# Operand tiles cleared by GpSimd in unit 1's pair stages, and unread bf16 products in the first four slots

## The diff under test

The four constant fills of one unit's operands move from unit 1's step 2 (`ROOT_1`) to its step 12 (`PAIR_0`), in the same layer, behind a wait for the two halves of that unit's `q_own`. GpSimd also writes a new bf16 tile `warm` from weights. In slots 0 to 3, after each of the four head groups, TensorE forms two products of a 128x128 and a 128x256 piece of `warm` into the bank that later takes the products with V; nothing reads them.

```diff
+FILL = 2
...
+        warm = sb("warm", [P, P + L], BF16)
...
+            def fill(n):
+
+                for _ in range(n):
+                    nc.tensor.matmul(PV_BANK[:, 0:L], warm[:, 0:P], warm[:, P:], start=True, stop=True)
...
                     if u == 0:
+                        pe.wait_ge(warm_set, 1)
                         pe.wait_ge(av_ready, 1)
...
                         if i < SLOTS:
                             a_half(i, f, half)
+                    if T < 0:
+                        fill(FILL)
...
                 if what == "retention":
                     retention(*at)
-                    if tuple(at) == (1, 0, ROOT_1):
-                        set_ones(0)
-                    if tuple(at) == (1, 1, ROOT_1):
-                        set_ones(1)
+                    for l in range(LAYERS):
+                        if tuple(at) == (1, l, PAIR_0):
+                            pool.wait_ge(even_done, pass_no(1, l))
+                            pool.wait_ge(odd_done, pass_no(1, l))
+                            set_ones(l)
+                    if tuple(at) == (1, 0, PAIR_0):
+                        pool.wait_ge(loaded[2], 16)
+                        nc.gpsimd.tensor_copy(warm[:], w["w1"][:, 0, 0:P + L]).then_inc(warm_set, 1)
```

More of the change, by code:

```diff
@@ L296, in build @@
             "o_mm o_res resb_done f1_mm gelu_done f2_mm f_res x_summed")
-        an_var, an_root, xh_done, x_turn, hT_done = sems("an_var an_root xh_done x_turn hT_done")
+        an_var, an_root, xh_done, x_turn, hT_done, warm_set = sems("an_var an_root xh_done x_turn hT_done warm_set")
         qk_mm = sems("aq_mm ak_mm")
```

## The computation

```python
# x is 32 sequences of 256 tokens of 128 values
# block 1: two layers of retention (8 heads of 16) with a gate and a feed-forward of 512
for i in range(2):
    h = layernorm(X, ln1)
    Q, K, V = xpos(h @ Wq), xpos(h @ Wk), h @ Wv
    Y = ((Q @ K.T) * D) @ V                 # D: decay, causal
    Y = (silu(h @ W_G) * groupnorm(Y)) @ W_O + X
    X = gelu(layernorm(Y, ln2) @ ffn_w1 + b1) @ ffn_w2 + b2 + Y
x = layernorm(x + X)
# block 2: attention (32 heads of 4), then one expert of width 512 per group of rows
xn = layernorm(x, ln_g, ln_b)
p = softmax(q(xn) @ k(xn).T / 2)
o = (p @ v(xn)) @ wo + x
y = gelu(o @ w1[e] + b1[e]) @ w2[e] + b2[e]
out = layernorm(x + y)
```

## Where the time went without the edit

| what | us |
|---|---|
| median of 3 runs | 310.69 (308.17 to 311.97) |
| the profiled execution's own time | 311.79 |
| its span (slowest core, core 0) | 310.0 |
| spans of the eight cores | 303.2 to 310.0 |
| TensorE busy (PE) | 240.4, 78% |
| VectorE busy (DVE) | 193.3, 62% |
| ScalarE busy (ACT) | 132.6, 43% |
| GpSimd busy (POOL) | 72.6, 23% |

### Its profile

How to read it: one execution, slowest core, us unless ns; L and a number is a source line. 1 busy time by engine, 2 the same in 40 slices (tenths; PEclk the granted TensorE clock), 3 DMA queues, 4 the chain that set the end, 5 groups by cost and what they waited for, 6 DMA issues and landing times.

```text
span 310.0 us, 5265 instructions; the slowest of 8 cores (303.2 to 310.0 us)
## 1 busy us (share of the span) xinstructions
PE 240.4 (78%) x2072; PEld 144.4 (47%) x2072; DVE 193.3 (62%) x399; ACT 132.6 (43%) x246; POOL 72.6 (23%) x123
## 2 busy tenths in 40 slices
PE   0748999488782999938794789888878887888891
PEld 0325678356541568725672323344434443433591
DVE  1496774654359487475334698688788879740125
ACT  1112204333212120614164336578587768666740
POOL 4590000312187000034235221112122112110003
PEclk9996999869977799978799855599999999999997
DMA  7920000000000000000007730000000000000001
GB/s 150 290 104 0 2 1 2 0 0 2 0 0 1 0 2 2 1 0 2 0 0 158 164 85 2 3 0 2 2 2 1 2 2 2 0 2 2 0 2 69
DMA packets 4776, 8.22 MB, mean 27 GB/s; under 512 B 528, under 2 KB 3856, under 8 KB 4624
## 3 DMA queue, kind: packets, MB, share of 16 engines
q1 hardware_dynamic: 4032, 7.23, 8.5%
q10 hardware_dynamic: 720, 0.66, 1.0%
HBM read 4.21 MB, written 0.52 MB: 15 GB/s over the span
## 4 chain that ended last, share of the span: by engine, by line
PE 57%; DVE 22%; issue 8%; ACT 6%; POOL 2%; DMA 2%; ACTq 1%; POOLq 0%; DVEq 0%; SPq 0%
PE bank L634 10%; PE bank L616 8%; DVE mx L1095 6%; PE bank L479 6%; PE bank L444 5%; PE bank L432 5%; DVE xh L182 4%; PE bank L543 4%; ACT prob_a L838 3%; PE bank L676 2%; PE bank L536 2%; PE bank L461 2%; PE bank L466 2%; DMA pack<-first 2%; PE bank L574 2%
## 5 line engine op out<-in xcount | busy, mean ns | idle before, releaser
L1095 DVE TENSOR_REDUCE mx<-bank 128x2 f32<-128x512 f32 x128 | 80.0, 684 | 16.4 <-PE bank L598 15.1
L838 ACT ACTIVATE prob_a<-bank 128x512 f32<-128x512 f32 x128 | 69.5, 605 | 28.7 <-PE bank L616 28.6
L616 PE MATMUL bank<-q_less,k_rows 32*128 32x256 bf16 x256 | 35.1, 288 | 12.2 <-DVE mx L1095 9.0
L598 PE MATMUL bank<-k_rows,q_rows 32*128 32x256 bf16 x256 | 41.9, 295 | 2.5 <-DVE mx L1095 2.5
L634 PE MATMUL bank<-prob_a,v_ones 128*32 128x256 f32 x512 | 36.9, 408 | 0.7 <-ACT prob_a L838 0.7
L461 PE MATMUL bank<-pack,xh 128*128 128x128 f32 x40 | 9.2, 373 | 30.1 <-DVE xh L182 30.1
L1048 DVE TENSOR_TENSOR scratch<-bank,pack 128x512 f32<-128x512 f32 x32 | 20.2, 684 | 13.0 <-PE bank L432 12.8
L616 PEld LDWEIGHTS bank<-q_less,k_rows 32*128 32x128 bf16 x256 | 10.6, 93 | 37.1 <-ACT prob_a L838 25.1
L174 POOL TENSOR_TENSOR var<-mv,eps 128x4 f32<-128x4 f32 x10 | 2.0, 199 | 105.4 <-DVE mv L167 105.4
L479 PE MATMUL bank<-hT,pack 128*128 128x512 f32 x32 | 22.8, 866 | 2.7 <-ACT hT L758 2.7
L950 POOL CAST m_part<-mx 128x16 bf16<-128x16 f32 x16 | 4.0, 253 | 78.9 <-DVE mx L1095 78.9
(11 more groups left out here) (115 smaller groups left out, 374.0 us busy)
## 6 DMA issues: line engine op xcount, KB each, us to landing
q_rows<-part_a SPq DMA_DIRECT2D x12, 128.0 KB, 2.4
pack<-third SPq DMA_DIRECT2D x1, 1286.0 KB, 14.1
pack<-second SPq DMA_DIRECT2D x1, 901.0 KB, 10.4
k_rows<-part_a SPq DMA_DIRECT2D x7, 128.0 KB, 2.5
pack<-fourth SPq DMA_DIRECT2D x1, 835.0 KB, 15.6
k_rows<-part_a ACTq DMA_DIRECT2D x5, 128.0 KB, 4.2
pack<-first SPq DMA_DIRECT2D x1, 580.0 KB, 6.4
x<-x SPq DMA_DIRECT2D x2, 256.0 KB, 5.6
```

The costliest lines, as they stand in the source:

```text
L598: m = nc.tensor.matmul(A_BANK[(a * QUADS + j) % 3][:, i * L:(i + 1) * L], q_rows[u][rows_of(j), t, q0:q0 + P], k_rows[u][rows_of(j), t, s ...
L616: m = nc.tensor.matmul(B_BANK[place["exp", T, f] % RING][:, i * L:(i + 1) * L], k_rows[u][rows_of(j), t, k0:k0 + P], q_less[T // MT % 2][r ...
L838: nc.scalar.activation(prob_a[T % 2][:, b_head(f)].rearrange("p k q -> p (k q)"), B_BANK[place["exp", T, f] % RING][:], ACT.Exp, scale=AE ...
L1095: nc.vector.tensor_reduce(mx[a // TILES][:, :, a % TILES, j], A_BANK[(a * QUADS + j) % 3][:].rearrange("p (q k) -> p q k", q=2), AX.X, ALU.max
```

## Timing with the edit

New time over old: 0.9587, so faster.

The changed kernel took 307.48 us at the median of four executions (297.17 to 316.03), and 298.59 us in a fifth; the kernel before took 311.33 us (308.17 to 312.0). The ratio is 0.9587, 95% interval 0.9465 to 0.9709: about 298.5 us for 311.3. The profiled execution took 297.17 us and its span is 295.3 us (core 2, the slowest); the spans of its cores are 289.8 to 295.3 us, against 303.2 to 310.0 before.

A forecast was written before the change was run, and what follows sets the result against it. It took the chain to be bound by unit 1's fill-held VectorE normalisation in each layer's early steps and by TensorE's low clock in the slots: 310.7 - 14.2 - 3 = 293.5 us, range 289 to 300.

The forecast's parts named there:

- the move gives 7.1 us in a layer, 14.2 in both: Each layer's early steps: unit 1's normalisation freed from the fills; 5.3 us of TensorE gap plus 1.8 us of lost clock.
- masking passes freely beside the fills: Unit 1's pair stages: the moved fills, about 11.5 us, do not hold masking, a tensor_tensor with a PSUM operand.
- strongest way to the other side: Each layer's pair stages: fills hold masking up to 11.5 us, 23 in all, giving 316.5 us; slower by over 2%: 0.02.
- the unread products in slots 0 to 3 hold the clock up to about 201 us and shorten the slots by 3 us: Slots, about 178 to 201 us: four groups of products with V take 1.00 instead of 1.86 us; 3 us counted.

## Review

### Why the prediction held in its larger part and missed in its smaller

**What made the kernel faster.** The four fills on GpSimd held up one kind of instruction on VectorE, the fp32 `tensor_scalar` from SBUF to SBUF with which unit 1 is normalised, and that stood on the path in both layers. In the kernel before, layer 1 has eight such instructions in its early steps: four of unit 0, ahead of the fills, and four of unit 1, beside them. The shortest of the eight took 336 ns, the longest 6882 (core 0):

```profile
L182 DVE TENSOR_SCALAR xh<-res,mv,rstd x8: 336/388/6882, 83.8 to 98.4; 128x128 f32<-128x128 f32 x8
```

On the eight cores unit 1's group of four took 6.8 to 8.5 us. With the fills moved and nothing else, it took 1.11 us on each of them and the kernel took 0.9565 of its time before (0.9517 to 0.9612). With the fills left in place and the normalisation written as an instruction with two SBUF operands, each took 0.34 us and one execution took 296.94 us, against 309.87 to 312.88 before. The two remedies agree, and they share nothing but that the `tensor_scalar` no longer meets the fills. That is shown, with one reserve: the second has a single comparable time, beside the trace of four cores with spans of 289.7 to 294.3 us. The Trainium skill, page "SBUF — State Buffer", section "Who interferes with whom", states that a `tensor_scalar` in a two-port mode and any GpSimd instruction take one shared port pair in turn, while an instruction with two SBUF inputs collides only with GpSimd instructions that read SBUF. The traces here agree: the `tensor_scalar` was held for up to 6.88 us, through the rest of one fill and the whole of the next, and instructions with two SBUF inputs took 0.34 and 0.69 us beside fills, which only write. No run here shows in which mode the `tensor_scalar` ran.

**The step "the move gives 7.1 us in a layer, 14.2 in both"** held. It counted 5.3 us for TensorE's gap and 1.8 us for the clock lost in it. The gap before, and the granted clock (third figure from the right) in the stretch after it, both core 0:

```profile
98.93 1.11 PE L461 MATMUL bank<-pack,xh 128*128 128x128 f32 x4 [5.32 <-DVE xh L182]
```

```profile
core 0: us, PE busy (x) PEld busy (x) DVE busy (x) ACT busy (x) POOL busy (x), PEclk, DMA share, GB/s
98.90:104.60 5.70, 5.23 (x12) 2.77 (x13) 2.94 (x5) 1.74 (x3) 0.00 (x0) 0.51 0.00 0
```

Measured: between unit 0's normalisation and the first masked-score product layer 1 became 7.7 us shorter, layer 0 reached that product 7.7 us sooner, and in the mean of the cores GpSimd's first cast of the attention block's row maxima came 14.6 us sooner. The four products after the gap went from 3.73 to 1.98 us as forecast; most of the 0.6 us beyond the forecast's 7.1 lies in the transposes ahead of them, which had run at the low clock too (1.11 us for four, now 0.60). The Trainium skill, page "TensorE: Matmul & The Clock Gate", section "What's actually happening", has half speed as the rest state that activity lifts; the trace agrees, as the granted clock was 0.51 in the 5.7 us after the idle 5.3 us, and 1.00 in the same products without the gap.

**The step "masking passes freely beside the fills"** held: 0.62 us for each masking beside the fills in their new place, as elsewhere. The strongest way to the other side, masking held for up to 11.5 us in each layer, did not come.

**The step "the unread products in slots 0 to 3 hold the clock up to about 201 us and shorten the slots by 3 us"** is the one that failed, twice over.

First, the products held the clock only while they ran. After them it fell on six of eight cores, and the half-speed stretch now lay wholly in the later slots (about 172 to 185 us on core 2), where TensorE also forms the products with V. From GpSimd's first to its last cast of row maxima, nearly the whole of the slots, the cores needed 1.0 us more in the mean (95.4 against 94.4), and 0.4 us more both in a second profile of the same kernel and with the products alone (94.8 each). So the term measured -0.4 to -1.0 us where +3 was expected. With the products alone the kernel stood at 1.0007 of its time.

Second, the prize was sized on one core, and too high there. The forecast took 1.86 less 1.00 us four times off the chain of core 0; that chain has three groups of products with V at 1.86 us, which start at 188.55, 192.47 and 197.20 us, and that is 2.6 us; the next one takes 1.00. The second and the third:

```profile
192.47 1.86 PE bank L634 x16
...
197.20 1.86 PE bank L634 x16
```

And core 0 was the exception, with 96.6 us in the slots where the seven others had 93.9 to 94.2. Windows of before, core 0 and then core 1:

```profile
185.00:189.00 4.00, 4.00 (x34) 1.54 (x34) 4.00 (x10) 3.54 (x7) 0.65 (x3) 0.50 0.02 4
189.00:193.00 4.00, 3.53 (x40) 1.30 (x36) 2.68 (x8) 2.19 (x5) 0.99 (x4) 0.50 0.00 0
```

```profile
185.00:189.00 4.00, 4.00 (x34) 1.63 (x34) 4.00 (x10) 3.31 (x6) 0.27 (x1) 0.50 0.00 0
189.00:193.00 4.00, 3.28 (x48) 1.09 (x40) 2.82 (x8) 2.07 (x5) 1.03 (x4) 0.87 0.00 0
```

Both are at the half level up to 189 us, with VectorE (the third busy figure) busy all of the last 4 us; then core 0 stays there to about 199 us, while the seven others are back at 1.00 by 193 us. With products up to slot 7 the clock stayed at 1.00 on every core and the slots took 93.7 or 93.8 us: 2.8 us less than core 0 before, 0.3 us less than the 94.1 us of the kernel with no products. The move alone had already brought every core of its profile to 94.0 to 94.2 us. Why core 0's slow stretch went with it is not shown.

**The time**: 293.5 us forecast, about 298.5 us by the ratio, inside the range of 289 to 300. Of the 5 us between, the products' term explains 3 to 4. Without that term the forecast is 296.5 us, and with the move alone the kernel took 296.46 us at the median of six executions (295.62 to 299.62). That the two lie so close is in part luck, as the sum left out how the slowest core stands apart from the rest: with the move alone the spans of the cores fell by 15.9 us in the mean (306.4 to 290.5) but the time by 14.6 (311.10 to 296.46), since seven cores needed 288.7 to 291.0 us and the slowest 294.8.

### What to carry to other kernels

A GpSimd fill can cost time although no engine waits for its result. List the VectorE instructions that run beside it by form: here the `tensor_scalar` from SBUF to SBUF was the victim, and it can be cured by moving the fill or by giving the instruction a second SBUF operand. Before buying TensorE's clock with unread work, ask in which stretch TensorE sets the pace, and keep the work going up to and through that stretch; read the cost of the low clock on every core, since the slowest core sets the time but the next one bounds what curing it can give (310.0 and 307.8 us here).

### What the runs showed of the hardware

A held instruction can outlast the boundary between two fills. Before, on core 0, a `tensor_scalar` of layer 1 was in flight for 6.88 us, from 91.3 to 98.2 us, longer than any one fill (3.51 and 3.72 us): one fill ended at 94.45 us and the next had begun at 94.40. Two such instructions overlap in flight, so both waited through the same time, and the other two of the group then took 0.6 us or less each. With the fills in their old place and the unread products kept, the same wait on core 0 was split. The instruction list of that line in layer 1, in the stretch up to the boundary between two fills and in the one after it:

```profile
L183 DVE TENSOR_SCALAR xh<-res,mv,rstd x2: 3930/4024/4119, 89.7 to 89.9; 128x128 f32<-128x128 f32 x2
...
L183 DVE TENSOR_SCALAR xh<-res,mv,rstd x2: 3635/3727/3819, 93.8 to 94.0; 128x128 f32<-128x128 f32 x2
```

The first two got through at that boundary, though not at an earlier one: they had started 0.6 us before the end of the fill in front (86.75 us and 3.51 us long). The next two were held by the next fill. The group took 7.56 us in the one trace and 7.99 us in the other, and on all eight cores of both kernels it ended 0.1 to 0.8 us after the last large fill of the row. So it is the row of fills that sets the loss here, and not where one instruction slips through.

The same program has cores whose clock falls at different points: of eight cores with the same instructions, two kept full clock after slot 3 and six lost it; in a second profile one kept it and seven lost it. With the products carried on to slot 7, all eight kept it.
